# A transformer block in FP32: the small loads and stores of the softmax denominators issued by ScalarE's DMA queue instead of SyncE's

**Trace summary.** How to read it: one execution, slowest core, us unless ns; L and a number is a source line. 1 busy time by engine, 2 the same in 40 slices (tenths; PEclk the granted TensorE clock), 3 DMA queues, 4 the chain that set the end, 5 groups by cost and what they waited for, 6 DMA issues and landing times.

```text
span 2810.4 us, 49503 instructions
## 1 busy us (share of the span) xinstructions
PE 2469.3 (88%) x19544; PEld 1368.3 (49%) x19544; DVE 1749.0 (62%) x2878; ACT 1426.2 (51%) x2622; POOL 1503.1 (53%) x706
## 2 busy tenths in 40 slices
PE   7998667988888898898998999879998887999998
PEld 5787532333333343343343434334443344888887
DVE  5443546766667676677776777667776624566653
ACT  3332124666566666566665666656666653222121
POOL 0000124677667677676776767767677754332320
PEclk9999877999899999899998999989999888999999
DMA  8655331222111222111221112211122112212300
GB/s 266 205 181 172 113 105 44 62 65 58 51 48 48 58 66 65 49 48 55 67 63 53 49 57 68 61 53 48 57 68 64 46 40 81 61 60 74 105 30 31
DMA packets 204948, 210.33 MB, mean 75 GB/s; under 512 B 112384, under 2 KB 145152, under 8 KB 195328
## 3 DMA queue, kind: packets, MB, share of 16 engines
q1 hardware_dynamic: 202224, 205.56, 24.1%
q10 hardware_dynamic: 2512, 1.86, 0.2%
HBM read 146.30 MB, written 60.82 MB: 74 GB/s over the span
## 4 chain that ended last, share of the span: by engine, by line
PE 55%; SPq 32%; DMA 6%; DVE 3%; ACT 2%; issue 1%; POOL 0%; ACTq 0%; POOLq 0%; DVEq 0%
SPq L506 22%; PE ps L1216 17%; PE ps L1347 10%; SPq L489 7%; PE ps L1456 6%; PE ps L1338 5%; PE ps L1313 5%; PE ps L1325 5%; PE ps L1327 3%; DMA sums_c<-partial_sums 2%; PE ps L1329 2%; DMA q_lo<-work 1%; PE ps L1334 1%; DVE part_max L1042 1%; PE ps L1225 1%
## 5 line engine op out<-in xcount | busy, mean ns | idle before, releaser
L686 POOL TENSOR_TENSOR work<-work 128x1024 f32<-128x1024 f32 x576 | 1352.3, 2385 | 676.2 <-ACT work L835 429.7
L1042 DVE TENSOR_REDUCE part_max<-ps 128x1 f32<-128x512 f32 x1984 | 1234.8, 683 | 348.0 <-PE ps L1313 347.3
L835 ACT ACTIVATE work<-ps 128x512 f32<-128x512 f32 x2048 | 1061.4, 603 | 559.2 <-PE ps L1334 512.3
L1347 PE MATMUL ps<-work 128*32 128x512 f32 x4096 | 581.6, 642 | 0.2 <-ACT work L835 0.2
L1313 PE MATMUL ps<-acts_r 32*128 32x512 f32 x1344 | 425.5, 489 | 168.0 <-DVE part_max L1042 162.2
L1216 PE MATMUL ps<-acts_r,weights_r 128*128 128x512 f32 x1536 | 381.0, 398 | 4.9 <-DVE acts_r L962 3.8
L1325 PE MATMUL ps<-acts_r 32*128 32x512 f32 x1408 | 305.9, 481 | 29.1 <-DVE work L975 20.6
L1216 PEld LDWEIGHTS ps<-acts_r,weights_r 128*128 128x128 f32 x1536 | 291.8, 192 | 69.7 <-issue 6.8
L1313 PEld LDWEIGHTS ps<-acts_r 32*128 32x128 f32 x1344 | 184.8, 190 | 280.6 <-DVE part_max L1042 250.2
L1325 PEld LDWEIGHTS ps<-acts_r 32*128 32x128 f32 x1408 | 147.7, 190 | 354.5 <-DVE part_max L1042 158.9
L1327 PE MATMUL ps<-acts_r 32*128 32x512 f32 x1408 | 263.9, 405 | 0.0
(11 more groups left out here) (88 smaller groups left out, 2432.5 us busy)
## 6 DMA issues: line engine op xcount, KB each, us to landing
acts_r<-k_hi SPq DMA_DIRECT2D x32, 1024.0 KB
acts_r<-k_lo SPq DMA_DIRECT2D x32, 1024.0 KB
work<-in_x SPq DMA_DIRECT2D x16, 1024.0 KB, 5.5
q_hi<-work SPq DMA_DIRECT2D x32, 256.0 KB, 2.6
q_lo<-work SPq DMA_DIRECT2D x32, 256.0 KB, 3.3
k_hi<-work SPq DMA_DIRECT2D x32, 256.0 KB, 2.6
k_lo<-work SPq DMA_DIRECT2D x32, 256.0 KB, 3.2
v_rows<-work SPq DMA_DIRECT2D x32, 256.0 KB, 2.0
```

Source lines behind the costliest of these rows:

```text
L686: nc.gpsimd.tensor_tensor(psum_acc[:, at], first, prob[:, t % RING, at], ALU.add).then_inc(add_ok, 1)
L835: nc.scalar.activation(prob[:, t % RING, j * CH:(j + 1) * CH], ps[:, bank, :], ACT.Exp, scale=SCALE).then_inc(exp_ok, 1)
L1042: nc.vector.tensor_reduce(part_max[:, r * TT + q // NQ, q % NQ:q % NQ + 1], ps[:, bank, :], AX.X, ALU.max).then_inc(a_max, 1)
L1347: mm = nc.tensor.matmul(ps[j * DH:(j + 1) * DH, O_BANK, :], v_sb[g % TWO][:, t, :], prob[:, t % RING, j * CH:(j + 1) * CH], start=(t == 0) ...
```

**Old kernel.**

| | before |
|---|---|
| time, median of 3 runs | 2795.83 us (2795.09 to 2797.91) |
| profiled execution | 2812.2 us, span 2810.4 us |
| mean granted TensorE clock | 0.927 |
| TensorE busy | 2469.3 us (88%) |
| VectorE busy | 1749.0 us (62%) |
| GpSimd busy | 1503.1 us (53%) |
| ScalarE busy | 1426.2 us (51%) |
| DMA queue of SyncE (q1) | 205.56 MB, 24.1% of 16 engines' time |
| DMA queue of ScalarE (q10) | 1.86 MB, 0.2% |

**Computes.**

```python
ada = silu(c) @ Wada + bada       # shift, scale and gate for attention and for the MLP
h = ln(x) * (1.0 + scale_msa) + shift_msa
q, k, v = h @ Wq + bq, h @ Wk + bk, h @ Wv + bv          # 16 heads of 32
A = softmax(q @ k.T / sqrt(32), axis=-1)
out = A @ v
x = x + gate_msa * (out @ Wo + bo)
h2 = ln(x) * (1.0 + scale_mlp) + shift_mlp
return x + gate_mlp * (gelu(h2 @ W1 + b1) @ W2 + b2)
```

**Modification.** The load of head g's partial sums and the store of its reciprocals are taken out of SyncE's list for a head. ScalarE issues the load after its step 4 of the following head, once both stores' semaphores show the partial sums in DRAM, and the store after its step 10, once VectorE has written the reciprocals. This holds for g = 0 to 29; the last two heads' loads and stores are issued by SyncE as before.

```diff
+STEP_FETCH, STEP_REC = 4, 10
...
                 store_head(g - 1, (g - 1) % TWO)
-                load_sums(g - 1)
-                store_rec(g - 1)
                 put_max(g + 1, (g + 1) % TWO)
...
+            def fetch_sums(g):
+
+                for b in range(2):
+                    act.wait_ge(sums_out[b], 16 * sums_before(USES[g + 1][1]["sums"][-1][3] + 1, b))
+                act.dma_start(sums_c[:], sums_dram[g * ND:(g + 1) * ND, :].rearrange("n (p x) -> p n x", x=NT)).then_inc(sums_in, 16)
+
+            def put_rec(g):
+
+                act.wait_ge(rec_ok, g + 1)
+                act.dma_start(rec_dram[g:g + 1, :].rearrange("o (p x) -> (o p) x", x=NT), rec_c[:]).then_inc(rec_out, 16)
...
             for g in range(1, G - 1):
-                probs(g)
+                probs(g, {STEP_FETCH: lambda: fetch_sums(g - 1), STEP_REC: lambda: put_rec(g - 1)})
```

**Predicted.** Attention was taken as bound by TensorE, stopped once per head by VectorE's wait for the partial sums. Saving 8.2 us in each of 30 heads, 246 us, took 2795.8 to about 2550 us, range 2522 to 2605.

**Effect.** Faster: a run takes 3.3% less time than it did.

| | before | after |
|---|---|---|
| time, median of 3 runs | 2795.83 us | 2698.56 us (2698.12 to 2715.83) |
| ratio to before, 95% interval | | 0.9666 (0.960 to 0.9732) |
| profiled execution, span | 2812.2, 2810.4 us | 2715.83, 2714.0 us |
| mean granted TensorE clock | 0.927 | 0.942 |

The account below looks back on a forecast made before the run.

Parts of the forecast that it names:

- the one stall of a head: VectorE at step 8 waits for the previous head's partial sums, stopping TensorE: 205.5 us in 31 heads, 6.6 us each.
- The price: Per-head saving in attention: TensorE idle 5.5 us plus 2.6 us at half clock, 8.1 us, taken as 8.2 in 30 heads.
- ScalarE's issue: The two moved issues cost ScalarE about 0.4 us each, in steps where it idles 0.6 us anyway.
- the feared slowdown by a blocked ScalarE: ScalarE's issue held 19.21 us like SyncE's stores, stopping exponentials and TensorE: 10.5 us lost per head, about 3110 us; slower 0.04.
- about 2 us: Time the partial sums' load takes in the head shown, from issue at 1243.47 to summing at 1245.56.
- The room of 9 us: ScalarE ends step 4 at about 1231.5, some 9 us before VectorE asks at about 1240.2, leaving room for contention.
- the load's place in SyncE's queue: The sums' load is late, not slow: it stands behind v's load, issue 7.33 us, and four output stores, 19.21 us.

**Why the prediction was wrong.**

**What it had right.** VectorE, after its step 8, waits for the load of the previous head's partial sums, and TensorE stops with it; the forecast took this as the one stall of a head. It is: with VectorE taking the sums four steps later, in the changed kernel, TensorE was busy 50.11 of 50.50 us of a head at clock 1.00, and the time was 0.9057 of before, which is 2532 us on the 2795.83 us of before. The price was nearly right too: 8.2 us in each of 30 heads was forecast, 246 us, and 0.0943 x 2795.83 = 264 us is what the stall costs, 7% more. ScalarE's issue was right at 0.38 us, not held in any head of the changed kernel (410 ns at most), so the feared slowdown by a blocked ScalarE did not arise.

**The step that failed.** The forecast took the load to need "about 2 us" wherever it is issued, with room for contention up to some 9 us, because it had landed in 2.2 us (median) from SyncE's queue. That figure held only for a load that waited its turn in that queue, behind the traffic. Issued beside the traffic, the load landed after 16.2 us in the median, and for that contention the forecast had no price. The issue came 17 us earlier, seen from VectorE: 3.9 us after VectorE asked for the sums in the median head before, 12.8 us before it asked after the change. The landing ate 14 us of these. VectorE's wait fell from 205.5 to 117.0 us and not to nothing, and the gain was 97 us and not 246.

The room of 9 us was itself misread, though on the safe side. It took ScalarE's step 4 to end at 1231.5, but the row that ends there is step 5; step 4 is the one before it and ends at 1228.86:

```profile
1226.79 2.06 ACT L835 ACTIVATE work<-ps 128x512 f32<-128x512 f32 x4 [0.64 <-POOL work L686]
```

The true room of 12.8 us was still less than the landing.

**The main cause.** Four DMA engines. SyncE's load of k broadcasts one source to four row groups and keeps its ring at 24.2% of 16 engines; as four separate loads of 32 partitions it showed 101.4%. On the four engines each 64-byte packet of the sums waits for one packet of 8 KB: 43 of each passed in 4 us. Of the load's 896 packets, 224 fall on these four, and they were the last to pass. Three runs show it. With k spread over 16 engines the sums landed in 2.3 us and the wait was 5.3 us; the time was 2615.99 us, ratio 0.931, and ScalarE then waited 70.9 us for its own stores. With k's packets cut to 4 KB, on the same engines, the sums' packets passed twice as fast, the wait was 17.7 us and the time 2550.06 us, ratio 0.9082. With the load of v in 128 packets instead of 2048 nothing changed (landing 16.4 us, ratio 0.9686; that load brings other data than the head's v, and the instructions behind it are the same).

The same four engines made the load late in the kernel before. The forecast laid that to the load's place in SyncE's queue and did not ask why the queue stood. With k spread and every issue left to SyncE, the wait of 205.5 us fell to 5.7 and the time to 2618.34 us, ratio 0.93, as with ScalarE issuing the load (0.931). So which queue issues the load did not matter once k was spread.

The trace of the kernel before had a hint: ahead of the stall the DMA engines were busy about a quarter of the time (the last figure but one of each row), and yet SyncE's issues of v and the four stores stood for 27 us.

```profile
1216.00:1224.00 8.00, 7.94 (x88) 3.52 (x84) 6.66 (x11) 6.25 (x13) 4.71 (x2) 1.00 0.26 83
1232.00:1238.00 6.00, 6.00 (x66) 2.68 (x64) 4.66 (x9) 4.73 (x9) 6.00 (x3) 1.00 0.25 105
```

Here a queue that stood while the engines as a whole were three quarters idle sat on few of them.

The Trainium skill, "DMA: Bandwidth & Descriptors", under "Issuing engines are not separate DMA queues", says that DMAs run on the same 16 engines and interleave whoever starts them, so that another issuer saves only the time it takes to issue, usually small. The landing of 16.2 us instead of 2.2 agrees with the interleaving. The time saved was not small here, as SyncE's queue had stood and the issue came 17 us earlier.

**Which part of the change earned the gain.** The load. With the load alone moved the kernel took 0.9589 (0.952 to 0.9658) of before, the whole change 0.9666 (0.960 to 0.9732). The store of the reciprocals was on no one's path: in the kernel before SyncE issued it at 1246.22 us and its next work, the maxima, at 1260.38, once VectorE had them ready.

**What to carry to other kernels.**

A DMA's landing time belongs to the place in which it was measured: moved from behind other traffic to beside it, it must be priced with that traffic on the engines that it shares. Before moving a small load to another queue, look at the share of the engines while the big one runs: here a steady quarter, with a queue that stood, meant that the big DMA ran on four of 16, and the small load, spread over all 16, ended with those four. The cheapest cures were to ask for the data later (2544.64 us) or to shorten the packets of the big load (2550.06 us); spreading the big load made the sums prompt, but other small stores then landed late, at 2615.99 us.

**What the runs showed of the hardware.**

- Two queues on the same engines shared them by packets and not by bytes: 43 packets of 64 bytes beside 43 of 8 KB in 4 us, and with 4 KB packets 135 beside 151 (those of all sizes on SyncE's ring) in 6 us.
- A broadcast to four row groups ran at a quarter of the engines' time, and the same bytes as four loads of 32 partitions at all of it, with 218 GB/s in place of some 90. A packet of 8 KB took 0.31 us on the four engines and 0.61 us with all 16 at work (medians).
- A store of 8 KB that met such spread loads at the start of a head took 9.03 us to land, 7.4 us of them before its first packet.
